# Softmax exponentials head by head on ScalarE, and two chained layer norms from one set of statistics

**Profiler page.** One profiled execution on the slowest core, in us unless ns is written; L12 is line 12 of the kernel. 1 busy time (PEld: TensorE's weight loads), 2 busy tenths in 40 slices (PEclk: granted clock), 3 DMA queues, 4 the chain that ended last, 5 costly groups with the idle time before them and its releaser, 6 DMA issues.

```text
span 636.7 us, 13556 instructions
## 1 busy us (share of the span) xinstructions
PE 536.8 (84%) x3197; PEld 456.7 (72%) x3198; DVE 367.6 (58%) x908; ACT 250.6 (39%) x492; POOL 332.6 (52%) x422
## 2 busy tenths in 40 slices
PE   2579998988998640699999999799999999999960
PEld 1368877776776520588888888688888888888850
DVE  1937889989996458266433436745544643355330
ACT  1145655555554122254332335424334433253210
POOL 4355576767766365375643435664754653346120
PEclk9779999999997555799999999899999999999995
DMA  7760000000000015201221266254154121522123
GB/s 213 239 273 2 33 18 26 26 17 25 25 25 27 17 37 146 84 19 18 41 37 25 33 183 194 60 140 124 26 140 115 26 48 25 172 58 33 17 23 138
DMA packets 27088, 46.57 MB, mean 73 GB/s; under 512 B 9718, under 2 KB 22544, under 8 KB 26768
## 3 DMA queue, kind: packets, MB, share of 16 engines
q1 hardware_dynamic: 15312, 35.77, 17.3%
q0 software_dynamic: 9088, 9.52, 9.3%
q10 hardware_dynamic: 2656, 0.91, 0.7%
HBM read 36.67 MB, written 11.61 MB: 76 GB/s over the span
## 4 chain that ended last, share of the span: by engine, by line
PE 55%; DVE 17%; issue 10%; DMA 8%; POOL 5%; ACT 1%; SPq 0%; DVEq 0%; POOLq 0%; ACTq 0%
PE psum L1174 15%; PE psum L1176 14%; PE psum L1175 14%; PE psum L1205 4%; DMA w_raw<-in_experts 4%; DVE picked L843 3%; DVE s_sb L805 3%; DVE stats L712 2%; PE psum L1056 2%; POOL rstd L492 2%; DMA wk<-in_wkT 1%; POOL s_sb L526 1%; PE psum L1214 1%; PE psum L1107 1%; PE psum L1072 1%
## 5 line engine op out<-in xcount | busy, mean ns | idle before, releaser
L1174 PE MATMUL psum<-w_hi,tb_hi 128*128 x288 | 118.3, 411 | 5.1 <-DVE tb_lo L1012 3.9
L1176 PE MATMUL psum<-w_hi,tb_lo 128*128 x288 | 114.5, 398 | 0.0
L1175 PE MATMUL psum<-w_lo,tb_hi 128*128 x288 | 114.1, 396 | 0.0
L1174 PE MATMUL psum<-w_hi,aT_hi 128*128 x288 | 85.2, 296 | 4.3 <-DVE aT_lo L1000 4.3
L1000 DVE TENSOR_TENSOR aT_lo<-psum,aT_hi 128x512 fp32r<-128x512 f32 x72 | 46.4, 686 | 64.5 <-ACT aT_hi L681 55.2
L1175 PE MATMUL psum<-w_lo,aT_hi 128*128 x288 | 82.2, 285 | 0.0
L1176 PE MATMUL psum<-w_hi,aT_lo 128*128 x288 | 82.1, 285 | 0.0
L576 POOL DMA_INDIRECT acc_rows<-o_sb,add_at x36 | 58.7, 1629 | 33.9 <-POOL add_at L574 33.9
L1006 DVE TENSOR_TENSOR act<-psum,silu 128x512 f32<-128x512 f32 x72 | 49.4, 687 | 33.2 <-PE psum L1176 26.7
L677 ACT ACTIVATE silu<-psum 128x512 f32<-128x512 f32 x36 | 21.6, 600 | 118.7 <-PE psum L1176 115.2
L1174 PEld LDWEIGHTS psum<-w_hi,tb_hi 128*128 128x128 f32 x288 | 55.0, 191 | 17.4 <-issue 7.4
(11 more groups left out here) (170 smaller groups left out, 1099.4 us busy)
## 6 DMA issues: line engine op xcount, KB each, us to landing
w_raw<-in_experts SPq DMA_DIRECT2D x24, 768.0 KB
w_raw<-in_experts SPq DMA_DIRECT2D x2, 3072.0 KB, 13.9
x_sb<-in_x SPq DMA_DIRECT2D x8, 256.0 KB, 5.8
z_rows<-rows SPq DMA_DIRECT2D x16, 128.0 KB
acc_rows<-x_sb SPq DMA_DIRECT2D x16, 128.0 KB, 3.2
ceil_f<-in_mask ACTq DMA_DIRECT2D x2, 308.0 KB, 11.8
blk<-lists POOLq DMA_DIRECT2D x36, 1.0 KB
rows<-z_rows,gather_at POOLq DMA_INDIRECT x36
```

Of the source, the lines that this page charges most:

```text
L1174: nc.tensor.matmul(dst, hi, weights(w_hi, slot, at, cols), start=first, stop=False)
L1175: nc.tensor.matmul(dst, hi, weights(w_lo, slot, at, cols), start=False, stop=False)
L1176: return nc.tensor.matmul(dst, lo, weights(w_hi, slot, at, cols), start=False, stop=last)
```

**Timings so far.**

- profiled execution: 638.29 us, span 636.7 us
- busy, whole span: PE 536.8, DVE 367.6, POOL 332.6, ACT 250.6 us
- first stage, tiles in work: about 28 to 245 us of the span
- second stage: about 245 to 636.7 us
- chain that ended last: PE 55%, DVE 17%, issue 10%, DMA 8%, POOL 5%, ACT 1%

**Reference program.**

```python
def _layernorm(x): return (x - mean(x)) / sqrt(var(x) + 1e-5)

# cross attention: 16 heads of 16 features, 77 keys
Q, K, V = proj(_layernorm(x), Wq, bq), proj(ctx, Wk, bk), proj(ctx, Wv, bv)
scores = einsum('bhqd,bhkd->bhqk', Q, K) / 4
attn = softmax(where(mask == 0, -1e9, scores))
x = x + (attn @ V) @ Wo.T + bo

# feed-forward part, on a layer norm of x
xf = _layernorm(x)
h = xf + (_layernorm(xf) * ln1_g + ln1_b) @ attn_w.T
t = _layernorm(h) * ln2_g + ln2_b
comb = softmax over the top 2 of 8 logits t @ gate_w.T
x = x + h + sum_e comb[:, e] * (silu(t @ gate_proj[e].T) * (t @ up_proj[e].T)) @ down_proj[e].T
```

**Patch.** GpSimd's subtraction of the maxima goes. VectorE writes the maxima with negative sign, and ScalarE takes the exponential of each of the 16 heads by an instruction of its own, with the head's negative maximum as bias. The factor 1/4 moves from the exponential to the query (and to its bias and to the mask's constant). TensorE waits for the exponentials in three rounds rather than for all of them. The second of the two chained layer norms is formed from the first one's statistics: since xf has the mean 0 and the variance v/(v+e), z is (x - m) times (v(1+e) + e^2)^-0.5. So xf's statistics, their inverse root, shift and application on ScalarE go, GpSimd forms two roots in one instruction, and VectorE applies both norms to x.

```diff
+ROUND_HEADS = [-(-min(4 * (r + 1) * P, SCORES) // KEYS) for r in range(PT_ROUNDS)]
...
 # GpSimd
-                nc.gpsimd.tensor_scalar(var_eps[norm][:, par:par + 1], mv[norm][:, par, 1:2], EPS, None, ALU.add).then_inc(eps[norm], 1)
+                roots = 2 if norm == 1 else 1
+                if norm == 1:
+                    nc.gpsimd.tensor_scalar(var_eps[norm][:, par, 1:2], mv[norm][:, par, 1:2], 1.0 + EPS, EPS * EPS, ALU.mult, ALU.add)
+                nc.gpsimd.tensor_scalar(var_eps[norm][:, par, 0:1], mv[norm][:, par, 1:2], EPS, None, ALU.add).then_inc(eps[norm], 1)
                 pool.wait_ge(eps[norm], number(t) + 1)
-                nc.gpsimd.tensor_tensor(rstd[norm][:, par:par + 1], var_eps[norm][:, par:par + 1], half_neg[:, :], ALU.pow).then_inc(rs[norm], 1)
+                nc.gpsimd.tensor_tensor(rstd[norm][:, par, 0:roots], var_eps[norm][:, par, 0:roots], half_neg[:, 0:roots], ALU.pow).then_inc(rs[norm], 1)
...
-                        pool.wait_ge(max_done, 2 * number(t2) + part + 1)
-                        nc.gpsimd.tensor_tensor(s3[:, h0:h1, :], s3[:, h0:h1, :],
-                                                s_max[:, par, h0:h1].unsqueeze(2).to_broadcast([P, h1 - h0, KEYS]),
-                                                ALU.subtract).then_inc(sub_done, 1)
...
 # ScalarE
-                                             bias=vecs[:, bq_c, m:m + 1]).then_inc(q_done, 1)
+                                             bias=bq_scaled[:, m:m + 1], scale=SCALE).then_inc(q_done, 1)
...
-                if within(t5, TILES):
-                    norm_apply(2, z[:, t5[1], :], xf[:, t5[1], :], t5, z_done)
...
-                    for part, (c0, c1) in enumerate(((0, FULL_HEADS * KEYS), (FULL_HEADS * KEYS, SCORES))):
-                        act_e.wait_ge(sub_done, 2 * number(t2) + part + 1)
-                        nc.scalar.activation(p_sb[:, t2[1], c0:c1], s_sb[:, t2[1], c0:c1], ACT.Exp, scale=SCALE).then_inc(p_done, 1)
+                    for h in range(HEADS):
+                        if h in (0, FULL_HEADS):
+                            act_e.wait_ge(max_done, 2 * number(t2) + (h >= FULL_HEADS) + 1)
+                        last = nc.scalar.activation(p_sb[:, t2[1], h * KEYS:(h + 1) * KEYS], s_sb[:, t2[1], h * KEYS:(h + 1) * KEYS],
+                                                    ACT.Exp, bias=s_negmax[:, t2[1], h:h + 1])
+                        if h + 1 in ROUND_HEADS:
+                            last.then_inc(p_done, 1)
...
 # VectorE
-                    norm_apply(1, xf[:, t5[1], :], of(x1_sb, t5), t5, xf_done)
+                    norm_apply(1, z[:, t5[1], :], of(x1_sb, t5), t5, z_done, root=1)
...
                 if within(t5, TILES):
-                    dve.wait_ge(xf_done, number(t5) + 1)
-                    norm_stats(2, xf[:, t5[1], :], t5)
+                    norm_apply(1, xf[:, t5[1], :], of(x1_sb, t5), t5, xf_done)
...
-                if within(t5, TILES):
-                    norm_moments(2, t5)
...
-                if within(t5, TILES):
-                    norm_shift(2, t5)
...
-                    nc.vector.reduce_max(s_max[:, t2[1], h0:h1], s3[:, h0:h1, :], AX_X).then_inc(max_done, 1)
+                    nc.vector.tensor_reduce(s_negmax[:, t2[1], h0:h1], s3[:, h0:h1, :], AX_X, ALU.max, negate=True).then_inc(max_done, 1)
...
 # TensorE
-                    pe.wait_ge(p_done, 2 * number(t3) + 2)
+                    pe.wait_ge(p_done, PT_ROUNDS * number(t3) + 1)
                     wait_count(pe, pT_done, PT_ROUNDS * number(t3))
                     weights_T(0).then_inc(pT_ps, 1)
+                    pe.wait_ge(p_done, PT_ROUNDS * number(t3) + 2)
                     if within(t6, TILES):
                         pe.wait_ge(h_done, number(t6) + 1)
                     weights_T(1).then_inc(pT_ps, 1)
...
+                    pe.wait_ge(p_done, PT_ROUNDS * number(t3) + 3)
                     pe.wait_ge(pT_done, PT_ROUNDS * number(t3) + 1)
                     weights_T(2).then_inc(pT_ps, 1)
```

More of the change, by code:

```diff
@@ L159, in xattn_moe @@
         ones = sb("ones", [P, P], BF16)
-        half_neg = sb("half_neg", [P, 1])
+        half_neg = sb("half_neg", [P, 2])
         head_of = sb("head_of", [P, HALF_HEADS])
@@ L165, in xattn_moe @@
         vecs = sb("vecs", [P, 6, KD])
+        bq_scaled = sb("bq_scaled", [P, KD])
         bq_c, bk_c, g1_c, b1_c, g2_c, b2_c = range(6)
@@ L173, in xattn_moe @@
         stats = sb("stats", [P, 2, 6])
[L174 to L177, removed]
+        mv = [sb(f"mv{i}", [P, 2, 2]) for i in range(3)]
+        var_eps = [sb(f"var_eps{i}", [P, 2, 2]) for i in range(3)]
+        rstd = [sb(f"rstd{i}", [P, 2, 2]) for i in range(3)]
+        shift = sb("shift", [P, 2])
         rows = sb("rows", [P, GATHERS, D])
@@ L180, in xattn_moe @@
         xnT = sb("xnT", [P, 2, KD, P])
-        s_max = sb("s_max", [P, 2, HEADS])
+        s_negmax = sb("s_negmax", [P, 2, HEADS])
         o_rec = sb("o_rec", [P, 2, HEADS])
@@ L300, in xattn_moe @@
         ceil_step, ceil_done, xb_done = sem("ceil_step"), sem("ceil_done"), sem("xb_done")
[L301 to L305, removed]
+        st = [sem(f"st{i}") for i in range(3)]
+        var = [sem(f"var{i}") for i in range(3)]
+        eps = [sem(f"eps{i}") for i in range(3)]
+        rs = [sem(f"rs{i}") for i in range(3)]
+        sh_done = sem("sh_done")
+        bq_done = sem("bq_done")
         xn_done, xnT_ps, xnT_done, q_ps, q_done = (
             sem(n) for n in ("xn_done", "xnT_ps", "xnT_done", "q_ps", "q_done"))
-        s_ps, s_done, max_done, sub_done, p_done, pT_ps, pT_done = (
-            sem(n) for n in ("s_ps", "s_done", "max_done", "sub_done", "p_done", "pT_ps", "pT_done"))
+        s_ps, s_done, max_done, p_done, pT_ps, pT_done = (
+            sem(n) for n in ("s_ps", "s_done", "max_done", "p_done", "pT_ps", "pT_done"))
         o_ps, orec_done, o_done, oT_ps, oT_done, wo_ps, x1_done = (
@@ L489, in inverse_root @@
                 wait_apart(pool, var[norm], number(t) + 1, pool_met)
-                nc.gpsimd.tensor_scalar(var_eps[norm][:, par:par + 1], mv[norm][:, par, 1:2], EPS, None, ALU.add).then_inc(eps[norm], 1)
+                roots = 2 if norm == 1 else 1
+                if norm == 1:
+                    nc.gpsimd.tensor_scalar(var_eps[norm][:, par, 1:2], mv[norm][:, par, 1:2], 1.0 + EPS, EPS * EPS, ALU.mult, ALU.add)
+                nc.gpsimd.tensor_scalar(var_eps[norm][:, par, 0:1], mv[norm][:, par, 1:2], EPS, None, ALU.add).then_inc(eps[norm], 1)
                 pool.wait_ge(eps[norm], number(t) + 1)
-                nc.gpsimd.tensor_tensor(rstd[norm][:, par:par + 1], var_eps[norm][:, par:par + 1], half_neg[:, :], ALU.pow).then_inc(rs[norm], 1)
+                nc.gpsimd.tensor_tensor(rstd[norm][:, par, 0:roots], var_eps[norm][:, par, 0:roots], half_neg[:, 0:roots], ALU.pow).then_inc(rs[norm], 1)
             def tiles(it):
-                t0, t2, t5, t6, t8 = (back(it, lag) for lag in (LN1, QK, LN2, MIX, SCATTER))
+                t0, t5, t6, t8 = (back(it, lag) for lag in (LN1, LN2, MIX, SCATTER))
                 if within(t0, TILES):
@@ L504, in tiles @@
                 if within(t6, TILES):
-                    inverse_root(3, t6)
-                if within(t5, TILES):
-                    inverse_root(2, t5, z_done)
+                    inverse_root(2, t6)
                 if within(t8, TILES):
@@ L599, in _ @@
             act_e.wait_ge(small_in, 16 * SMALL)
+            nc.scalar.activation(bq_scaled[:, :], vecs[:, bq_c, :], ACT.Copy, scale=SCALE).then_inc(bq_done, 1)
+            act_e.wait_ge(bq_done, 1)
             def tiles(it):
@@ L609, in weights_out @@
                     nc.scalar.activation(pT[:, t3[1], c0:c0 + n, :], bank[4 + r % 2][:, 0:n * P], ACT.Copy).then_inc(pT_done, 1)
[L611 to L614, removed]
                 if within(t2, TILES):
@@ L647, in tiles @@
                 if within(t0, TILES):
-                    norm_apply(0, xn[:, t0[1], :], of(x_sb, t0), t0, xn_done)
+                    par = t0[1]
+                    act_e.wait_ge(sh_done, number(t0) + 1)
+                    nc.scalar.activation(xn[:, par, :], of(x_sb, t0), ACT.Identity, bias=shift[:, par:par + 1],
+                                         scale=rstd[0][:, par, 0:1]).then_inc(xn_done, 1)
                 if within(t2, TILES):
-                    for part, (c0, c1) in enumerate(((0, FULL_HEADS * KEYS), (FULL_HEADS * KEYS, SCORES))):
-                        act_e.wait_ge(sub_done, 2 * number(t2) + part + 1)
-                        nc.scalar.activation(p_sb[:, t2[1], c0:c1], s_sb[:, t2[1], c0:c1], ACT.Exp, scale=SCALE).then_inc(p_done, 1)
+                    for h in range(HEADS):
[5 more added lines that the diff above has]
+                            last.then_inc(p_done, 1)
             pipeline(act_e, tiles, TILES, LIST, SCATTER)
@@ L716, in norm_moments, with norm_shift, norm_apply @@
                 nc.vector.bn_aggr(mv[norm][:, t[1], :], stats[:, t[1], :]).then_inc(var[norm], 1)
```

(21 more changed lines are left out.)

**Forecast.** VectorE sets the period before; after, ScalarE at 9.2 us plus waits gives 10.4 us. Gains of 14 to 15 us (full pipeline) and about 4 (drain), less 1 to 2 (first tiles), give 619 us, between 608 and 631.

**After the run.** Change in run time: -2.6%.

The changed kernel takes 620.56 us (median of 4 runs, 620.13 to 621.15) beside 637.85 us (median of 4 runs) for the kernel before: a ratio of 0.9737, 95% interval 0.9705 to 0.9770. The profiled execution's span fell from 636.7 to 618.6 us, by 18.1 us.

What follows compares the result with a forecast made beforehand.

Steps and rivals of the forecast that it cites:

- The main cause: Full pipeline: GpSimd's subtraction blocks VectorE's 128x16 product; removing it takes some 1.5 us per tile off VectorE's path.
- 14 to 15 us from the full pipeline: Full tile pipeline: gain from about twelve iterations at 1.2 us each.
- 4 from the drain: Drain: gain of about 4 us, because its layer norm loses a round between engines.
- 1 to 2 in the first tiles: First tiles: 1 to 2 us given back, because of a longer exponential.
- the expert stage: From 245 us on: claimed to be untouched by the change.
- a cycle of query, scores, maxima and exponentials: Full pipeline: ScalarE at about 9.2 us per tile, with waits around this cycle, gives a period of 10.4 us.
- the 9.6 us that VectorE alone was to need: Full pipeline: VectorE's own need after the change, about 9.6 us per tile.
- The price of a short exponential: ScalarE: 0.28 us each by estimate, so sixteen take 4.5 us per tile in place of 1.4.
- the slower outcome: Short exponential at 0.45 us: ScalarE needs 12 us per tile, period 12.7, about 648 us; chance of slower 0.06.
- About twelve iterations gain 1.2 us each: Full pipeline: number of iterations that gain and gain of each, 14 to 15 us together.

**Why the prediction came out right, and which of its terms did not.**

**The main cause held.** Before, GpSimd's subtraction of the maxima kept VectorE, then the limit of the full pipeline, from working: a 128x16 product took 1697 ns and a 128x2 copy 427 ns, and they take 164 and 169 ns without the subtraction, 1.79 us per tile. The copy's row before:

```profile
L853 DVE COPY pair<-tokens 128x2 int32 x4 | 1.7, 427 | 0.1
```

With the subtraction removed but the old layer norm kept, the kernel took 621.7 us, against 620.6 with the whole change and 637 to 638 before. The control: with the subtraction left out and two wide exponentials the kernel took 610.2 us; with the same subtraction running beside them, its result unused, 620.8 us, and the full pipeline's nine intervals grew from 88.5 to 97.5 us. VectorE waits for GpSimd's inverse roots as long in the one as in the other (1.1 us in four tiles). So in the full pipeline it is the time on GpSimd beside VectorE that costs, not the place in the chain from maxima to exponentials. The Trainium skill, "SBUF — State Buffer", section "Who interferes with whom", says that VectorE and GpSimd share a pair of ports under an exclusive lock, and that a VectorE instruction with two SBUF inputs contends with a GpSimd instruction that reads SBUF. The trace agrees for the product, which has two such inputs: it ends 0.04 us after the GpSimd instruction beside it. The copy, with one input, ends 0.02 us after its one, while a 128x16 reduce between them wasn't held (0.17 us).

**The sum came out near, by terms that missed in both directions.** The forecast was 619 us: 14 to 15 us from the full pipeline and 4 from the drain, less 1 to 2 in the first tiles. Measured were 620.6 us; in the profiled executions the terms were 10.4, 6.5 and 1.1 us, with 2.3 us more from the expert stage, which the forecast had as untouched and which nothing here explains. The pipeline's shortfall of 4 us was made up by the other two, so the nearness of the total is luck.

**The period was forecast at 10.4 us and measured at 10.36, by another ring than the one named.** The forecast saw a cycle of query, scores, maxima and exponentials, with ScalarE at 9.2 us per tile and 1.2 us of waits for which it gave no row. The chain of waits leaves VectorE's maxima out: ScalarE's exponentials and query copy are followed by TensorE's scores, and by the transposes and projections that stand behind the scores in TensorE's order, before ScalarE can go on to its next exponentials. ScalarE works 8.5 us per tile in this ring and waits 1.7 us ahead of one copy; that the forecast's sum of work and waits came to the same is luck too. TensorE was no term of the forecast, though before the change it was busy 62.76 of 71 us, 10.3 us per tile; after, it is busy 39.93 of 41.50 us, the busiest engine. And the 9.6 us that VectorE alone was to need were taken from the period of 11.65 us, waits included; its busy time fell from 10.6 to 8.6 us per tile.

**The price of a short exponential was 0.256 us instead of 0.28**, so 4.1 us per tile instead of 4.5; the slower outcome, at 0.45 us, was far off. The Trainium skill, "ScalarE: Activation LUTs", section "What ACT_TABLE_LOAD costs", gives such an instruction 280 ns and 0.833 ns per column, with 93 ns of overlap back to back; for 77 columns that is an estimate of 344 ns, and of 251 ns from start to start. The trace agrees, with 346 and 250 ns. The price of sixteen of them is real all the same: two wide exponentials without a subtraction are 10.3 us faster in all.

**The number of tiles that gain was too high.** "About twelve iterations gain 1.2 us each" gave 14 to 15 us; the pipeline is full for nine intervals between score copies, which gained 1.16 us each, 10.4 us together. Before that VectorE wasn't yet the limit (intervals of 8.2 to 10.9 us), and there the longer exponentials took back 1.1 us, as forecast.

**The drain gave 6.5 us instead of 4, and mostly for another reason than the layer norm.** With the old layer norm put back into the changed kernel, the drain grew by only 1.0 us, though at a higher clock in one iteration, as follows. Marked by the products of hot and place, three of its iterations took 7.84, 13.00 and 10.11 us before and 6.37, 9.59 and 8.63 us after. In the first, VectorE's busy time fell from 7.15 to 5.00 us; with the old layer norm put back the iteration takes 6.07 us, so this gain isn't that of the second layer norm formed from the first one's statistics (the identity). In the third, the kernel with the old layer norm put back takes 10.16 us, so the identity gives its 1.5 us there, at clocks of 0.50 to 0.54 in all three. The middle one, the largest, goes with TensorE's granted clock. Windows view of before, then of after, over this iteration (length, busy time of TensorE, its weight load, VectorE, ScalarE and GpSimd, then the granted clock and DMA):

```profile
201.19:214.19 13.00, 11.03 (x44) 9.17 (x42) 5.47 (x30) 2.85 (x9) 5.21 (x10) 0.50 0.07 21
```

```profile
190.39:199.98 9.59, 7.38 (x45) 6.47 (x44) 5.62 (x27) 2.47 (x7) 4.77 (x9) 0.84 0.09 28
```

The same 44 or 45 products take 11.03 us at half clock, the level of 1.2 GHz, and 7.38 us at a mean of 0.84. In the other kernels this iteration took 12.79 us at 0.50 (the identity with the subtraction kept), 12.60 at 0.52 (no subtraction), 9.32 at 0.87 (the unused subtraction) and 8.70 at 1.00 (the old layer norm put back). The order by clock is the order by time, whatever of the change is in the kernel. That the clock caused this difference was not isolated by a run, and each clock is that of one profiled execution.

**The two parts don't add.** With the identity alone the kernel took 625.8 us, 11.5 us less than before; with the exponentials alone 15.6 less; with both 17.3. While VectorE is the limit, shorter work on it counts: the period fell to 10.98 us with the identity alone. Of the 0.85 us less that VectorE was busy per tile there, about 0.6 were shorter holds and only the rest the shorter layer norm. Once the ring of ScalarE and TensorE is the limit, it doesn't.

**What to carry to other kernels.**

A tiny VectorE instruction with a mean ten times that of its twin (here 1697 ns against 175) can be a wait inside the instruction: look for a GpSimd instruction that ends when it does, and count the held time as lost to VectorE, even when nothing depends on GpSimd's result. It was less than GpSimd's own time here, 1.79 us of 2.43 us of subtraction per tile, and not every VectorE instruction was held. Count the iterations in which the engine that is relieved really is the limit, from the intervals of one repeated instruction, before a gain is multiplied by them. Two savings on one engine don't add up when the first already moves the limit to another.

**What the runs showed that was not expected.**

- ScalarE waited 1.7 us per tile in the changed kernel although it is in the ring that sets the period, and a 0.60 us instruction put into this wait cost nothing (92.5 us for nine intervals with and without it).
- TensorE's own order is the next floor: with the exponentials cheap it was busy 39.66 of 39.70 us, 9.9 us per tile, where VectorE was busy 8.5.
- In the drain TensorE's granted clock differed between kernels whose drains do nearly the same work: 0.50, 0.84 and 1.00 in the same iteration, which took 13.00, 9.59 and 8.70 us. What decided it is open: in the iteration ahead TensorE was busy 4.92 of 7.84 us in the kernel whose clock then stood at 0.50, 4.69 of 6.37 us in the one at 0.84, and 4.69 of 6.07 us in the one at 1.00, but also 4.69 of 6.37 us in the one with no subtraction, at 0.52.
